# Attention on a graph: silu, second gate matmuls, tanh and gate store moved within and across iterations

## The edit

The gates' transposes go from behind visit 0 to behind visit 4, VectorE's copy from visit 1 to 5, the first matmuls from visit 3 to 8, the silu from visit 6 of ScalarE to visit 11 (just ahead of the next exponentials), the second matmuls from visits 8 and 10 to 13 and 15, and the tanh from visits 10 and 11 to visits 2 and 3 of the next iteration. The store follows an iteration later, into rows shifted by one iteration, behind the loads. The load of the gather indices is issued ahead of the waits for the other tables. A first pair of matmuls and a last pair of tanh fill and drain the shifted pipeline.

```diff
@@ -1098,9 +1098,11 @@
 
         @block.sync
         def _(sp):
+            def sources(i, p):
+                sp.dma_start(index[:, p, :], M.src_col[:, bass.ds(i * U, U)]).then_inc(index_up[p], 16)
+
             def tables(i, p):
                 v = i * U
-                sp.dma_start(index[:, p, :], M.src_col[:, bass.ds(v, U)]).then_inc(index_up[p], 16)
                 row = M.local_row[bass.ds(v * P, U * P)].rearrange("(o n) -> o n", o=1)
                 sp.dma_start(local_b[:, p, :], row.broadcast_to([P, U * P])).then_inc(tables_up[p], 16)
                 sp.dma_start(local_c[:, p, :], M.local_col[:, bass.ds(v, U)]).then_inc(tables_up[p], 16)
@@ -1117,8 +1119,10 @@
 
             sp.dma_start(tile_r, M.tile.rearrange("(o n) -> o n", o=1)).then_inc(tiles_up, 16)
             sp.dma_start(block_r, M.block.rearrange("(o n) -> o n", o=1)).then_inc(tiles_up, 16)
-            tables(0, 0)
-            tables(1, 1)
+            for p in range(2):
+                sources(p, p)
+            for p in range(2):
+                tables(p, p)
             V1_d, b1_d, V2_d, b2_d = gates
             blocks = [sp.alloc_register(f"sp{layer}_block{v}") for v in range(QUAD)]
             for n in range(2):
@@ -1153,6 +1157,7 @@
                 i = j * 2 + p
 
                 sp.wait_ge(gathered[p], j * (16 * U) + 16 * U)
+                sources(i + 2, p)
                 sp.wait_ge(shrunk_up, i + 1)
                 sp.wait_ge(hot_up, 4 * i + 4)
                 tables(i + 2, p)
@@ -1160,9 +1165,9 @@
                 if copies:
                     sp.wait_ge(attr_copied[p], j * 16 + 16)
                 attributes(i + 2, p)
-                sp.wait_ge(gates_up, 2 * i + 4)
-                sp.dma_start(M.gates[layer - 1][bass.ds(i * P, P), :], gate[:, p, :, :].rearrange("p v f -> p (v f)"))\
-                    .then_inc(gate_stored[p], 16)
+                sp.wait_ge(gates_up, 2 * i + 2)
+                sp.dma_start(M.gates[layer - 1][bass.ds(i * P, P), :], gate[:, 1 - p, :, :].rearrange("p v f -> p (v f)"))\
+                    .then_inc(gate_stored[1 - p], 16)
                 if copies:
                     copy(away + (i * CHUNK + AHEAD * CHUNK), bass.ds(i * CHUNK + AHEAD * CHUNK, CHUNK), attr_copied[p])
 
@@ -1178,11 +1183,13 @@
                 for p in range(2):
                     turn(j, p, False)
             sp.wait_ge(tiles_up, 32)
+            sp.wait_ge(gates_up, 2 * NI + 2)
+            sp.dma_start(M.gates[layer - 1][NI * P:NI * P + P, :], gate[:, 1, :, :].rearrange("p v f -> p (v f)")).then_inc(gate_stored[1], 16)
             for p in range(2):
-                sp.dma_start(M.gates[layer - 1][(NI + p) * P:(NI + p + 1) * P, :], gate[:, p, :, :].rearrange("p v f -> p (v f)"))\
+                sp.dma_start(M.gates[layer - 1][(NI + p + 1) * P:(NI + p + 2) * P, :], gate[:, p, :, :].rearrange("p v f -> p (v f)"))\
                     .then_inc(gate_stored[p], 16)
                 sp.wait_ge(rbf_up[p], (NI // 2 + 1) * 16 * QUAD)
-                sp.wait_ge(gate_stored[p], (NI // 2 + 2) * 16)
+                sp.wait_ge(gate_stored[p], (NI // 2 + 2 + p) * 16)
                 sp.wait_ge(tables_up[p], (NI // 2 + 1) * 16 * TABLES)
                 sp.wait_ge(index_up[p], (NI // 2 + 1) * 16)
 
@@ -1277,6 +1284,8 @@
             pe.wait_ge(tiles_up, 32)
             pe.wait_ge(ready, 1)
             pe.wait_ge(gate_weights_up, 80)
+            for c in range(2):
+                pe.matmul(psH[:, c, :], ones_wide[:, :], b2_wide[:, 0:1].broadcast_to([P, 512]), start=True, stop=True).then_inc(gate_in, 1)
             for _ in prepare(0, 0, 0):
                 pass
 
@@ -1288,14 +1297,14 @@
                     pe.wait_ge(hot_up, 4 * i + 4)
                     for u in range(U):
                         sums(i, p, u)
-                        if u == 0:
+                        if u == 4:
                             gate_turn(i, p, j)
-                        if u == 3:
+                        if u == 8:
                             gate_first(i)
-                        if u in (8, 10):
-                            gate_second(i, (u - 8) // 2)
                         if u in after:
                             next(steps, None)
+                        if u in (13, 15):
+                            gate_second(i, (u - 13) // 2)
                     for _ in steps:
                         pass
 
@@ -1315,14 +1324,14 @@
                     ins.then_inc(gate_hidden_up, 1)
 
             def tanh(i, p, j, c):
+
                 if c == 0:
-                    act.wait_ge(gate_stored[p], j * 16 + 16)
+                    act.wait_ge(gate_stored[1 - p], j * 16 + 16)
                 act.wait_ge(gate_in, 2 * i + c + 1)
-                act.activation(gate[:, p, 2 * c:2 * c + 2, :].rearrange("p v f -> p (v f)"), psH[:, c, :], ACT.Tanh, scale=0.5)\
+                act.activation(gate[:, 1 - p, 2 * c:2 * c + 2, :].rearrange("p v f -> p (v f)"), psH[:, c, :], ACT.Tanh, scale=0.5)\
                     .then_inc(gates_up, 1)
 
             act.wait_ge(gate_weights_up, 80)
-            act.sem_inc(gates_up, 2)
             for p in range(2):
                 act.sem_inc(gate_stored[p], 16)
             weights(0, 0)
@@ -1335,12 +1344,13 @@
                             row = G[:, p, u, h * HW:h * HW + D]
                             ins = act.activation(row, row, ACT.Copy, scale=G[:, p, u, h * HW + D:h * HW + HW])
                         ins.then_inc(weighed, 1)
-                        if u == 6:
+                        if u in (2, 3):
+                            tanh(i, p, j, u - 2)
+                        if u == OWN - 1:
                             silus(i)
-                        if u >= OWN - 2:
-                            tanh(i, p, j, u - (OWN - 2))
-                        if u == OWN - 1:
                             weights(i + 1, 1 - p)
+            for c in range(2):
+                tanh(NI, 0, NI // 2, c)
 
         @block.vector
         def _(dve):
@@ -1476,7 +1486,7 @@
                     dve.load(regs, tile_r[0:1, bass.ds(i * U, U)])
                     for u in range(U):
                         add(i, p, u)
-                        if u == 1:
+                        if u == 5:
                             gate_copy(i)
                         if u in weigh_after:
                             weigh(i, p, weigh_after[u])
@@ -1707,7 +1717,7 @@
             def tables(i, p):
                 sp.dma_start(local_c[:, p, :], M.local_col[:, bass.ds(i * U, U)]).then_inc(tables_up[p], 16)
                 for n in range(len(EARLY)):
-                    sp.dma_start(early[:, p, n, :, :].rearrange("p v f -> p (v f)"), M.gates[n][bass.ds(i * P, P), :])\
+                    sp.dma_start(early[:, p, n, :, :].rearrange("p v f -> p (v f)"), M.gates[n][bass.ds(i * P + P, P), :])\
                         .then_inc(tables_up[p], 16)
                 sp.load(regs, block_r[0:1, bass.ds(i * U, U)])
                 for u in range(OWN * Q):
@@ -2116,7 +2126,7 @@
         self.xh = dram("xh", (S.NT * P, F))
         self.attr_all = dram("attr", (2 * S.EB * P, NR))
         self.attr = self.attr_all[0:S.EB * P, :]
-        self.gates = [dram(f"gates{n}", ((S.NI + 2) * P, QUAD * F)) for n in range(len(EARLY))]
+        self.gates = [dram(f"gates{n}", ((S.NI + 3) * P, QUAD * F)) for n in range(len(EARLY))]
         self.record = [dram(f"record{d}", (S.EB * P, 4), I32) for d in range(2)]
```

## The computation

```python
def gat_conv(h, src, dst, W, al, ar, residual):
    feat = (h @ W).reshape(N, H, D)              # 4 heads of 64
    el = jnp.sum(feat * al, axis=-1)
    er = jnp.sum(feat * ar, axis=-1)
    e = jax.nn.leaky_relu(el[src] + er[dst], NEG_SLOPE)
    emax = jax.ops.segment_max(e, dst, num_segments=N)
    ex = jnp.exp(e - emax[dst])
    denom = jax.ops.segment_sum(ex, dst, num_segments=N)
    a = ex / denom[dst]
    msg = feat[src] * a[:, :, None]
    rst = jax.ops.segment_sum(msg, dst, num_segments=N)
...
gate = jax.nn.sigmoid(jax.nn.silu(rbf @ W1 + b1) @ W2 + b2)   # rbf: 64 attributes of each edge
msg = gate * h[src]
aggr = jax.ops.segment_sum(msg, dst, num_segments=h.shape[0])
```

## Baseline

| | |
|---|---|
| time, median of 3 runs | 8252.56 us |
| span of the profiled execution | 8245.6 us |
| the profiled execution's own time | 8247.37 us |
| TensorE busy | 6258.0 us (76%) |
| VectorE busy | 5844.3 us (71%) |
| GpSimd busy | 5376.0 us (65%) |
| ScalarE busy | 4573.5 us (55%) |

### Its profile

One profiled execution on the slowest core, in us unless ns is written; L12 is line 12 of the kernel. 1 busy time (PEld: TensorE's weight loads), 2 busy tenths in 40 slices (PEclk: granted clock), 3 DMA queues, 4 the chain that ended last, 5 costly groups with the idle time before them and its releaser, 6 DMA issues. The chain is left out here.

```text
span 8245.6 us, 163743 instructions
## 1 busy us (share of the span) xinstructions
PE 6258.0 (76%) x31396; PEld 4445.5 (54%) x31397; DVE 5844.3 (71%) x16890; ACT 4573.5 (55%) x14214; POOL 5376.0 (65%) x5301
## 2 busy tenths in 40 slices
PE   0578888888888758888888888506888888888879
PEld 0445555555555545555555555305666666666668
DVE  4577777777777767777777777786666666666633
ACT  0467777777777547777777787652222222222222
POOL 1277777777777467777777777517777777777721
PEclk9888888888888879889898888758999999999989
DMA  3555655555655545555555555565555555555533
GB/s 63 160 154 174 177 173 172 172 170 173 175 170 159 153 141 154 153 152 155 155 153 154 152 158 150 162 192 157 161 155 161 156 158 156 162 157 158 157 116 108
DMA packets 814276, 1285.12 MB, mean 156 GB/s; under 512 B 458724, under 2 KB 548632, under 8 KB 812634
## 3 DMA queue, kind: packets, MB, share of 16 engines
q0 software_dynamic: 266736, 753.44, 33.4%
q1 hardware_dynamic: 547402, 531.03, 20.0%
q10 hardware_dynamic: 80, 0.02, 0.0%
HBM read 1088.41 MB, written 248.31 MB: 162 GB/s over the span
## 5 line engine op out<-in xcount | busy, mean ns | idle before, releaser
L1197 POOL DMA_INDIRECT attend_G<-table,attend_index x3392 | 3486.5, 1028 | 1276.2 <-issue 838.2
L1246 PE MATMUL attend_psP<-attend_G,attend_hot 128*128 128x260 f32 x6656 | 2334.0, 458 | 219.8 <-DVE attend_hot L1355 111.9
L1336 ACT ACTIVATE attend_G<-attend_G 128x64 f32<-128x64 f32 x9984 | 2447.9, 339 | 6.8
L1742 POOL DMA_INDIRECT messages_G<-h,messages_index x1696 | 1735.0, 1023 | 572.4 <-issue 438.4
L1246 PEld LDWEIGHTS attend_psP<-attend_G,attend_hot 128*128 128x128 f32 x6656 | 1230.3, 214 | 742.9 <-DVE all_acc L1449 305.1
L1449 DVE TENSOR_TENSOR all_acc<-all_acc,attend_psP 128x260 f32 x3120 | 1307.0, 419 | 249.6 <-PE attend_psP L1246 133.6
L1796 PE MATMUL messages_psP<-messages_G,messages_hot 128*128 128x256 f32 x3328 | 881.4, 394 | 97.9 <-DVE all_acc L1895 96.8
L1274 PE MATMUL attend_psH<-attend_V,attend_hidden 128*128 128x256 f32 x3328 | 865.5, 390 | 0.0
L1833 ACT ACTIVATE messages_gate<-messages_psG 128x512 f32<-128x512 f32 x416 | 248.4, 597 | 1090.3 <-PE messages_psG L1788 1090.3
L1788 PE MATMUL messages_psG<-messages_W,messages_hidden 128*128 128x256 f32 x3328 | 846.1, 384 | 0.0
L1895 DVE TENSOR_TENSOR all_acc<-all_acc,messages_psP 128x256 f32 x1664 | 694.8, 418 | 205.7 <-DVE messages_G L1877 85.7
(11 more groups left out here) (254 smaller groups left out, 8107.2 us busy)
## 6 DMA issues: line engine op xcount, KB each, us to landing
attend_local_b<-local_row SPq DMA_DIRECT2D x212, 512.0 KB
gates<-attend_gate SPq DMA_DIRECT2D x212, 512.0 KB
messages_early<-gates SPq DMA_DIRECT2D x212, 512.0 KB
attend_G<-table,attend_index POOLq DMA_INDIRECT x3392
attr<-in_edge_attr_dram SPq DMA_DIRECT2D x96, 512.0 KB, 6.1
attend_rbf<-attr SPq DMA_DIRECT2D x848, 32.0 KB
messages_G<-h,messages_index POOLq DMA_INDIRECT x1696
messages_rbf<-attr SPq DMA_DIRECT2D x848, 32.0 KB
```

Source lines behind the costliest of these rows:

```text
L1197: pool.indirect_dma_start(G[:, p, u, :], None, M.table, bass.IndirectOffsetOnAxis(index[:, p, u:u + 1], 0))\
L1246: pe.matmul(psP[:, u % BANKS, 0:ROW], hot[:, p, u, :], G[:, p, u, :], start=True, stop=True).then_inc(summed, 1)
L1336: ins = act.activation(row, row, ACT.Copy, scale=G[:, p, u, h * HW + D:h * HW + HW])
L1742: pool.indirect_dma_start(G[:, p, u, :], None, M.h3, bass.IndirectOffsetOnAxis(index[:, p, u:u + 1], 0))\
```

## Measured

Run time went down by 1.6%.

The kernel takes 8115.57 us after the change (median of 4 runs, 8112.04 to 8125.83), against 8252.23 us before (4 runs, 8242.27 to 8252.85). The ratio is 0.9842, with a 95% interval of 0.9829 to 0.9855: 1.6% faster, 137 us.

What follows compares the result with a forecast made beforehand. GpSimd's gathers alone need about 20.1 of 22.6 us an iteration, leaving 438 us to win. Terms for TensorE, ScalarE and indices, less new waits, were taken as net 0.8 us, 166 us over 208 iterations: 8085 us, range 7930 to 8280.

Steps and rivals of the forecast that it cites:

- a net 0.8 us an iteration: Attention layers: gain left after new waits take part back, over 208 iterations 166 us.
- ScalarE's wait pays where it held the next weights: ScalarE ahead of the tanh: most of its 5 us goes, paying only where it held the next weights.
- TensorE's wait for VectorE's copy made the sums late: TensorE before the gates' first matmuls: 2.7 us an iteration makes sums late; 1 to 2 us should go.
- The ceiling: GpSimd ahead of the gathers, both layers: 438 us can be won before the gathers set the pace.
- The indices: GpSimd's wait for gather indices: asked for earlier, 0.8 us an iteration goes.
- New waits: No work is removed; VectorE starves at the turn and becomes the limit mid-iteration, so part comes back.
- The starved turn: Turn of the iteration: 5.3 us of second matmuls stand together there and VectorE starves.
- the forecast's way to a slower kernel: Second matmuls at the turn delay first sums and tanh: 0.5 us an iteration, about 8355 us; slower 0.19.

## Afterwards

### Why the prediction was right, and which steps of it were not

The kernel became 1.6% faster, from 8252.23 to 8115.57 us, where 8085 us was forecast; a net 0.8 us an iteration was forecast, and 1.1 us in the first attention layer and 0.4 us in the second were measured. The forecast sum was near (0.75 us an iteration as the mean of the two layers). The 0.8 us was an estimate of what is left of several terms, and two reasons behind it did not hold, so the nearness is in part luck.

**The main cause.** About half of the gain comes from freeing ScalarE's tanh of its wait. Before, ScalarE stood 4.1 us an iteration in the first layer, ahead of the tanh, until TensorE had done the gates' second matmuls. The change lets the tanh work on matmuls of the iteration before, and that wait is 0.2 us. With the tanh freed in the kernel before (it read another operand, all else stood in its old place) the kernel took 8168.95 us against 8239.79 us: 0.88% of the 1.58%. Nearly all of it was in the first layer, where an iteration went from 22.51 to 21.79 us; the second, where the wait was 3.4 us, went from 21.84 to 21.77 us.

**A step that failed: that ScalarE's wait pays where it held the next weights.** It held them in neither layer. Before, in each of the 126 iterations read, VectorE's differences were ready only 0.02 to 0.17 us after ScalarE had loaded the exponential's table, so the exponentials could not have started earlier; with the tanh freed ScalarE stood 3.5 us for these differences instead. What differs between the layers is what SyncE has queued behind the tanh: the 512 KB store of the gates in both, and in the first layer also a copy of 512 KB. The load of the gather indices went out 2.7 us behind that copy before the change, and 6.1 us behind it with the tanh freed; the wait of GpSimd for the indices, 42.0 us over 53 iterations, went to 0.6 us. How much of the gain passes that way is not separated: issuing the index load early, and nothing else, brought 0.12%. The gathers have a part too, as with one gather of 16 left out of the kernel before, and the tanh still waiting 3.5 us, the first layer fell by 0.64 us an iteration.

**The other step that failed: that TensorE's wait for VectorE's copy made the sums late.** The forecast expected 1 to 2 us of this 2.7 us wait to go, and all of it went; but that is not what made the kernel faster as far as any run shows. With the first matmuls two visits later in the kernel before and nothing else changed, the wait was gone too and the kernel took 8484.91 us, 3.0% longer; with ScalarE's tanh freed as well it still took 8419.44 us. VectorE had work during that wait (busy 1.82 of 2 us where TensorE was busy 0.04), and the later place put 1.1 us of matmuls ahead of the small matmuls that VectorE waits for next: its waits rose from 3.7 to 4.9 us an iteration in the second layer. That this order is the cause is argued; the second matmuls also took 1.1 us an iteration longer there, and the sums 0.6 us less, at the same mean clock. In the changed kernel the wait is gone as well, with everything else moved too, and no run tells what that part of the new order is worth. The length of the iteration follows VectorE's waiting: in all eleven kernels measured (the two, and nine with a few moves made or undone) the iteration less VectorE's waits is 18.0 to 18.2 us (before 22.51 - 4.3 and 21.84 - 3.7, after 21.40 - 3.3 and 21.46 - 3.4). That is bookkeeping, but it shows where to look: VectorE's queue and what TensorE has queued ahead of each answer to it. The Trainium skill, "Perfetto Trace Analysis", section "Optimization Strategies", says: "When the matmul engine is idle waiting for other engines to finish their work, optimize those engines that are blocking the critical path to keep the matmul engine going." Its condition is the critical path, and here removing the matmul engine's longest wait by itself lengthened the kernel by 3.0%.

**The ceiling was mis-sized.** The forecast took 438 us of GpSimd's waiting as the most that could be won, with 0.25 us of issue for a gather. Gathers that follow at once are 0.30 us apart, also where the profile names TensorE as the releaser, so real waiting was 1276.2 - 3392 x 0.30 = 259 us. And the changed kernel did not run into the gathers: with one of 16 left out the changed kernel took 8067.81 us, 48 us less, though 1.3 us an iteration, 271 us in all, was taken from GpSimd.

**The indices were mis-sized.** 0.8 us an iteration was forecast for the early load. The wait existed in the first layer only (42.0 us over 53 iterations), and the early load alone brought 0.12% (8228.22 against 8239.79 us), and GpSimd waited more for TensorE instead (101.4 against 87.1 us). In the changed kernel it is worth 0.1 to 0.4%, and with the load put back behind its old waits the index wait stays away.

**New waits came, as forecast.** ScalarE stands 2.1 us ahead of the silu and 2.0 us ahead of the exponentials, and VectorE waits 1.5 us at the turn (1.4 us before) and 1.0 us for the ends of the runs (before, 1.1 us in the first layer and 0.5 us in the second). The starved turn cost little here, so the forecast's way to a slower kernel, the second matmuls holding up the turn, did not come true. The same second matmuls at the turn, with the first matmuls left at visit 3 and the tanh freed, gave 8305.65 us, 0.8% slower than before.

**What stays open.** Freeing the tanh gives 0.88% and the early indices 0.1 to 0.4%. The rest, from 21.8 us an iteration to 21.5 us in both layers, comes with TensorE's new order. Which part of that order pays is not shown. None of the moves that were tried alone paid: first matmuls at visit 5 cost 3%, at visit 6 in the changed kernel 8% (8757.08 over 8115.57 us), and second matmuls at the turn 1.6%, each in the setting in which it was tried; transposes and copy were not moved alone. Why the first layer before had the longer tanh wait (4.1 against 3.4 us) is not shown either; with one gather fewer it was 3.5 us there.

### What to carry to other kernels

An engine's longest wait in the profile need not cost time; look at what its partner does during that wait, and count the partner's waits. When an engine waits, look also at what else is queued behind its result, such as a store and the transfers behind the store. When two in-order engines answer each other many times an iteration, a microsecond of side work should stand where the other has work queued, and its place has to be tried with the rest of the order in place, since moves that pay together can each lose alone. A step that ends a chain for another engine (here the tanh) can be taken from the iteration before, so that its input is there when its engine comes to it; here that took the wait from 4.1 to 0.2 us.

### What the runs showed of the hardware

The kernel before with the tanh freed and the second matmuls moved to the turn ran its two layers at different granted clocks of TensorE, 0.90 and 0.83, with 22.22 and 23.02 us an iteration, and its runs spread over 72 us (8264.64 to 8337.15) where the other kernels spread over 11 to 33 us. The clock has two levels in these rows, 1.00 (2.4 GHz) and 0.50 (1.2 GHz); in the changed kernel with its first matmuls moved from visit 8 to visit 6 it was 0.77 on average, and 0.50 in the stretch that began while TensorE had just stood idle for 2.25 us before the first matmuls. Kernels with a mean of 0.88 had idle stretches too, so which order of work keeps the clock is not settled here.

In the first layer of the kernel before, where GpSimd waited for the small load of the indices, its gather started 6.0 us (median) after the load was issued, with two transfers of 512 KB issued 3.5 and 2.7 us ahead of the load; with these 6.9 and 6.1 us ahead, it started 2.2 us after. Two gathers that follow at once stand 0.30 us apart on GpSimd, also where the profile names another engine as the releaser.
